# V computed behind the scores with the softmax's 1/sum in it, and experts in whole tiles with marks for their scatters' waits

**Profiler page.** How to read it: one execution, slowest core, us unless ns; L and a number is a source line. 1 busy time by engine, 2 the same in 40 slices (tenths; PEclk the granted TensorE clock), 3 DMA queues, 4 the chain that set the end, 5 groups by cost and what they waited for, 6 DMA issues and landing times. The chain is left out here.

```text
span 1362.5 us, 25368 instructions
## 1 busy us (share of the span) xinstructions
PE 1220.6 (90%) x7814; PEld 711.1 (52%) x7815; DVE 787.6 (58%) x2173; ACT 542.1 (40%) x926; POOL 467.3 (34%) x519
## 2 busy tenths in 40 slices
PE   6999999999999999999999998889899889979980
PEld 4444544444444454454454455666666666656650
DVE  5567676667677676676676666663444444444340
ACT  4345444444434534535534533333333333333320
POOL 1010430431331332242242233554444444434453
PEclk9999999999999999999999999899999999999995
DMA  6111431431341440441341232786777777767765
GB/s 232 47 62 47 172 116 73 157 137 67 140 151 51 140 169 33 140 171 34 137 171 55 87 127 92 228 202 133 141 154 158 151 150 156 151 124 154 158 95 76
DMA packets 64629, 171.79 MB, mean 126 GB/s; under 512 B 7232, under 2 KB 11328, under 8 KB 58432
## 3 DMA queue, kind: packets, MB, share of 16 engines
q0 software_dynamic: 30464, 72.43, 23.9%
q1 hardware_dynamic: 34112, 98.66, 22.1%
HBM read 81.87 MB, written 89.19 MB: 126 GB/s over the span
## 5 line engine op out<-in xcount | busy, mean ns | idle before, releaser
L1520 PE MATMUL ACC<-VV,PR 128*128 128x512 f16 x768 | 181.3, 379 | 41.8 <-DVE PR L1205 41.8
L535 POOL TENSOR_SCALAR ve<-mv 128x4 f32<-128x4 f32 x32 | 6.2, 194 | 561.2 <-DVE mv L842 561.2
L1352 PE MATMUL ACC<-XN,W1H 128*128 128x256 f16 (+1 forms) x1280 | 194.1, 265 | 1.0 <-DVE XN L989 1.0
L1352 PE MATMUL ACC<-XN,W1L 128*128 128x256 f16 (+1 forms) x640 | 160.0, 264 | 0.0
L1352 PE MATMUL ACC<-XTH,WM 128*128 128x512 f16 x512 | 155.9, 381 | 2.8 <-DVE WM L983 2.8
L595 POOL DMA_INDIRECT out_dram<-XTL,token x54 | 84.3, 1560 | 206.6 <-DMA out_dram<-XTL,token 99.0
L1352 PE MATMUL ACC<-WV,XTH 128*128 128x512 f16 x512 | 152.3, 379 | 0.0
L1352 PE MATMUL ACC<-TT,XTH 128*128 128x512 f16 x512 | 152.2, 379 | 0.0
L565 POOL DMA_INDIRECT sorted_x<-X2S,slot x128 | 136.9, 1070 | 42.1 <-issue 36.6
L1520 PEld LDWEIGHTS ACC<-VV,PR 128*128 128x128 f16 x768 | 70.2, 97 | 133.3 <-issue 32.7
L1352 PEld LDWEIGHTS ACC<-XN,W1H 128*128 x1280 | 121.6, 101 | 14.8 <-issue 1.3
(11 more groups left out here) (237 smaller groups left out, 2228.8 us busy)
## 6 DMA issues: line engine op xcount, KB each, us to landing
XBUF<-sorted_x SPq DMA_DIRECT2D x56, 528.0 KB, 6.5
XBUF<-in_x_dram SPq DMA_DIRECT2D x16, 1024.0 KB, 5.8
ADJ<-in_adj_dram SPq DMA_DIRECT2D x16, 1024.0 KB, 7.3
out_dram<-XBUF SPq DMA_DIRECT2D x16, 1024.0 KB, 3.9
wraw<-in_L_ffn_W_dram SPq DMA_DIRECT2D x16, 512.0 KB, 4.3
XBUF<-sorted_x SPq DMA_DIRECT2D x24, 264.0 KB
sorted_x<-X2S,slot POOLq DMA_INDIRECT x128
PR<-in_L_gnn_wq_dram SPq DMA_DIRECT2D x1, 1024.0 KB, 5.7
```

The costliest lines, as they stand in the source:

```text
L535: pool.tensor_scalar(ve[:, q, :], mv[:, q, :, 1], 1.0, EPS, ALU.mult, ALU.add).then_inc(s_ln, 1)
L1352: last = pe.matmul(bank, left(a, k), right(c, k), start=(k == 0 and n == 0), stop=(k == terms - 1 and n == 2))
L1520: mm = pe.matmul(ACC[j][:, :], PR[:, a, k, j * P:(j + 1) * P], VV[:, c, k, :], start=(k == 0 and n == 0), stop=(k == JT - 1 and n == 2))
```

**Starting point.**

| what | value |
|---|---|
| median of 3 runs | 1363.76 us |
| the profiled execution, its span | 1364.23 us, 1362.5 us |
| TensorE matmul busy | 1220.6 us (90%) |
| VectorE, ScalarE, GpSimd busy | 787.6, 542.1, 467.3 us |
| 550 to 650 us, in the graphs: TensorE busy, its clock, DMA share | 94.68 us of 100, 1.00, 0.32 |
| 1050 to 1150 us, in the experts: the same | 90.58 us of 100, 1.00, 0.74 |
| 1250 to 1275 us: the same | 20.21 us of 25, 0.93, 0.67 |
| 1325 to 1362.5 us, the end: the same | 0.46 us of 37.5, 0.54, 0.51 |

**Computes.**

```python
q, k, v = f @ wq, f @ wk, f @ weight              # f = layernorm(x), per graph 512 x 512
alpha = maximum(q @ k.T, 0) * (adj != 0)
alpha = softmax(alpha, axis=1)                    # over the rows n, for each m
x = x + alpha @ v
xf = layernorm(x).reshape(8192, 512)
logits = xf @ Wg                                  # 8 experts
topk_scores, topk_idx = top_k(logits, 2)          # gates: softmax of the two
h = relu(xf @ W1[e])                              # 512 -> 256
y = h @ W2[e]                                     # 256 -> 512
x = x + sum over the two experts of gate * y
```

**Patch.** In each graph the scores follow T, and V follows the scores. The probabilities are kept without the division by their sum; the factor 1/sum is put on the rows of V when its bank is read, with one reciprocal for the four parts. The next graph's first layernorm tiles, the routing and the placing move in the order of ScalarE and VectorE accordingly.

The experts run in 71 whole tiles of 256 rows, 11 of them from the early table. The rows behind the end of an expert in its last tile are padding, and the tiles left over repeat the last one with a factor of zero. Two marks per tile come from the table: the first is set when the expert has changed or the tile is padded or left over, the second when the tile is padded or left over. The scatters wait for the four tiles before only with the first mark, and the second scatter of a tile for its first only with the second mark. The pads are sixteen scatters in place of eight.

```diff
-    NF = (2 * T - E * (ROWS - 1)) // ROWS
-    HALVES = (2 * T + E * (P - 1)) // P - NF * SUB
-    NT = NF + -(-HALVES // SUB)
-    UNITS = SUB * (NT - NF)
-    EARLY = 8
+    NT = (2 * T + E * (ROWS - 1)) // ROWS
+    EARLY = 11
...
-            def pad(e):
+            def pad(h, e):
...
             def rows_early(n):
+                if n > RING:
+                    turn = pool.value_load(TURN[0:1, 0, n:n + 1], min_val=0, max_val=2 * 16)
                 pool.wait_ge(y_first, n + 1)
                 pool.wait_ge(y_second, n + 1)
-                if n > 0:
-                    pool.wait_ge(y_added[(n - 1) % RING], added(n - 1))
+                for back in range(1, min(n, RING - 1) + 1):
+                    if n - back < RING:
+                        pool.wait_ge(y_added[(n - back) % RING], added(n - back))
+                    else:
+                        pool.wait_ge(y_added[(n - back) % RING], added(n - back - RING) + turn)
+                    settle(pool)
                 for s in range(SUB):
                     add(n % RING, s)
 
             def rows_late(i, t):
-                n, q, g = EARLY + ROUND * i + t, (EARLY + t) % RING, t % RING
-                if 0 < g < RING - 1:
-                    turn = pool.value_load(TURN[0:1, bass.ds(slot_of(i, t), 1)], min_val=0, max_val=2 * 16)
+                n, q = EARLY + ROUND * i + t, (EARLY + t) % RING
+                first = pool.value_load(TURN[0:1, 0, bass.ds(slot_of(i, t), 1)], min_val=0, max_val=2 * 16)
+                second = pool.value_load(TURN[0:1, 1, bass.ds(slot_of(i, t), 1)], min_val=0, max_val=16)
                 pool.wait_ge(y_first, n + 1)
                 settle(pool)
                 pool.wait_ge(y_second, n + 1)
                 settle(pool)
-                if g == 0:
-                    pool.wait_ge(y_added[(q - 1) % RING], added_late(i, t - 1))
+                for back in range(1, RING):
+                    pool.wait_ge(y_added[(q - back) % RING], added_late(i, t - back - RING) + first)
                     settle(pool)
-                elif g < RING - 1:
-                    for back in range(1, g + 1):
-                        pool.wait_ge(y_added[(q - back) % RING], added_late(i, t - back - RING) + turn)
-                        settle(pool)
-                else:
-                    for back in range(1, RING):
-                        pool.wait_ge(y_added[(q - back) % RING], added_late(i, t - back))
-                        settle(pool)
                 add(q, 0)
-                if g == RING - 1:
-                    pool.wait_ge(y_added[q], added_late(i, t) - 16)
-                    settle(pool)
+                pool.wait_ge(y_added[q], added_late(i, t - RING) + second)
+                settle(pool)
                 add(q, 1)
...
-                    act.wait_ge(prob_scale, 4 * b + j + 1)
-                    act.activation(PR[:, 0, j, :], EX[:, j % 2, :], ACT.Copy, scale=srs[:, j:j + 1]).then_inc(prob_high, 1)
-
-                for j in range(JT):
+                    act.wait_ge(exp_ready, 4 * b + j + 1)
+                    act.activation(PR[:, 0, j, :], EX[:, j % 2, :], ACT.Copy, scale=SPROB).then_inc(prob_high, 1)
+
+                def v_high_part(j):
                     act.wait_ge(v_psum, 4 * b + j + 1)
-                    act.activation(VV[:, 0, j, :], ACC[j][:, :], ACT.Copy, scale=TO32).then_inc(v_high, 1)
-                    if j == 1 and routed:
-                        x2_t(b - 1, 2)
-                        x2_t(b - 1, 3)
+                    if j == 0:
+                        act.wait_ge(v_scale, b + 1)
+                    act.activation(VV[:, 0, j, :], ACC[j][:, :], ACT.Copy, scale=srs[:, j:j + 1]).then_inc(v_high, 1)
+
+                relu(0)
+                relu(1)
+                exp_and_high(0)
+                if routed:
+                    x2_t(b - 1, 2)
+                    x2_t(b - 1, 3)
+                relu(2)
+                exp_and_high(1)
+                relu(3)
+                exp_and_high(2)
+                exp_and_high(3)
+                v_high_part(0)
+                v_high_part(1)
+                if routed:
+                    gate(b - 1)
+                v_high_part(2)
+                v_high_part(3)
...
+                changed, partial = turned[:, 0, 0:late], turned[:, 1, 0:late]
+                step(dve.tensor_tensor(partial, traw[:, 1:late + 1], traw[:, 0:late], ALU.not_equal))
+                step(dve.scalar_tensor_tensor(out=partial, in0=traw[:, 0:late], scalar=float(E), in1=partial,
+                                              op0=ALU.is_ge, op1=ALU.max))
+                step(dve.tensor_scalar(TURN[:, 1, EARLY:], partial, 16.0, None, ALU.mult))
+                step(dve.tensor_tensor(changed, TAB[:, 0, EARLY:], TAB[:, 0, EARLY - 1:NT - 1], ALU.not_equal))
+                step(dve.tensor_tensor(changed, changed, partial, ALU.max))
+                step(dve.tensor_scalar(TURN[:, 0, EARLY:], changed, float(2 * 16), None, ALU.mult))
...
-                def inverse_sum(j):
-                    dve.wait_ge(exp_ready, 4 * b + j + 1)
-                    dve.reciprocal(srec[:, j:j + 1], ssum[:, j:j + 1]).then_inc(sum_inverse, 1)
-                    dve.wait_ge(sum_inverse, 4 * b + j + 1)
-                    dve.tensor_scalar(srs[:, j:j + 1], srec[:, j:j + 1], SPROB, None, ALU.mult).then_inc(prob_scale, 1)
-
                 def prob_low(j):
                     dve.wait_ge(prob_high, 4 * b + j + 1)
-                    dve.scalar_tensor_tensor(out=PR[:, 1, j, :], in0=EX[:, j % 2, :], scalar=srs[:, j:j + 1],
+                    dve.scalar_tensor_tensor(out=PR[:, 1, j, :], in0=EX[:, j % 2, :], scalar=SPROB,
                                              in1=PR[:, 0, j, :], op0=ALU.mult, op1=ALU.subtract).then_inc(prob_low_ready, 1)
 
-                for j in range(JT):
-                    if j == 2 and not front:
-                        early_table()
+                def inverse_sums():
+                    dve.wait_ge(exp_ready, 4 * (b + 1))
+                    dve.reciprocal(srec[:, :], ssum[:, :]).then_inc(sum_inverse, 1)
+                    dve.wait_ge(sum_inverse, b + 1)
+                    dve.tensor_scalar(srs[:, :], srec[:, :], TO32, None, ALU.mult).then_inc(v_scale, 1)
+
+                def v_low_part(j):
                     dve.wait_ge(v_high, 4 * b + j + 1)
-                    dve.scalar_tensor_tensor(out=VV[:, 1, j, :], in0=ACC[j][:, :], scalar=TO32, in1=VV[:, 0, j, :],
-                                             op0=ALU.mult, op1=ALU.subtract).then_inc(v_low, 1)
-                    if j == 1 and routed:
-                        x2_low(b - 1, 2)
-                        x2_low(b - 1, 3)
-                    if j == 2 and front:
-                        dve.wait_ge(x_loaded[1 - par], 16 * (i + 1 + par))
-                        statistics(b + 1, 1 - par, 0)
+                    dve.scalar_tensor_tensor(out=VV[:, 1, j, :], in0=ACC[j][:, :], scalar=srs[:, j:j + 1],
+                                             in1=VV[:, 0, j, :], op0=ALU.mult, op1=ALU.subtract).then_inc(v_low, 1)
+
+                masked_max(0)
+                masked_max(1)
+                prob_low(0)
+                if routed:
+                    x2_low(b - 1, 2)
+                    x2_low(b - 1, 3)
+                masked_max(2)
+                prob_low(1)
+                masked_max(3)
+                prob_low(2)
+                inverse_sums()
+                prob_low(3)
                 if routed:
                     route(b - 1)
-
-                masked_max(0)
-                masked_max(1)
-                for j in range(JT):
-                    inverse_sum(j)
-                    prob_low(j)
-                    if j + 2 < JT:
-                        masked_max(j + 2)
-
+                v_low_part(0)
+                v_low_part(1)
                 if front:
-                    xt_low(b + 1, 1 - par, [0, 1])
+                    dve.wait_ge(x_loaded[1 - par], 16 * (i + 1 + par))
+                    statistics(b + 1, 1 - par, 0)
                 else:
-                    early_factors()
-                for j in range(JT):
-                    if j == 2 and not front:
-                        rows_low(0, 0)
+                    early_table()
+                v_low_part(2)
+                v_low_part(3)
...
+                def x1(j):
                     dve.wait_ge(attention_psum, 4 * b + j + 1)
                     dve.scalar_tensor_tensor(out=Xt(par, j), in0=ACC[j][:, :], scalar=g_res[:, 0:1], in1=Xt(par, j),
                                              op0=ALU.mult, op1=ALU.add).then_inc(x1_ready, 1)
-                    if j == 1:
-                        if front:
-                            xt_low(b + 1, 1 - par, [2, 3])
-                        if routed:
-                            place(b - 1, 1 - par, i - 1 + par)
-                    if j == 2:
-                        statistics(b, par, 1, range(3))
+
+                if routed:
```

(134 more changed lines are left out.)

86 lines of the change are left out of this document (25 added, 61 removed).

**Outcome.** Change in run time: -4.4%.

The kernel after took 1305.09 us (median of 4 runs, 1302.89 to 1305.64), the kernel before 1364.7 us beside it: a ratio of 0.9561, 95% interval 0.9532 to 0.9589. That is faster by 59.6 us; the forecast was 1312 us in a range of 1280 to 1345 us. Of all the runs told here one was slow, the kernel with the new graphs alone once at 1585.57 us and a granted clock of 0.749 where its others had 0.971 to 0.973, and it is left out; the kernel with the old waits put back ran only once.

What follows compares the result with a forecast made beforehand. The prediction took TensorE to bound the graphs, and TensorE held up by the scatters the experts. Graphs, experts, tail and pads summed to 1364 - 24 - 25 - 5 + 2 = 1312 us, range 1280 to 1345.

Steps and rivals of the forecast that it cites:

- The graphs, 24 us forecast: Sixteen graphs: V's matmuls behind the scores hide the softmax from the attention product, gaining 16 x 1.5 = 24 us.
- the wait left over: Graphs: 1.1 us of TensorE waiting per graph was expected to remain, of 2.6 us each before.
- the order: Graphs: V's 48 matmuls, about 10 us, stand between scores and attention product, and the softmax ends in that time.
- this chain: VectorE behind the last softmax part: routing, two V remainders, statistics, two V remainders, ending about when the attention product asks.
- The experts, 25 us forecast: Experts: marks leave some seven waits, so 71 tiles take 447 us against about 472 us, gaining 25 us.
- The rival: Experts, follow-up runs: halved tiles are slow by themselves, the old waits cost within 6 us; no chance given.
- The price of a tile: Experts: 6.1 us of TensorE when nothing waits, 7.1 each before over five tiles; taken as 6.3 us.
- the multiplication: Experts: 71 tiles at 6.3 us make 447 us, against about 472 us for 850 to 1325 us before.
- More pads, 2 us forecast: Pad scatters: eight more of them cost about 2 us.
- The tail, 32 us forecast: Chained scatters behind the last matmul: 37 us before, stays near 32 as spare tiles are chained; 5 us gained.
- The other side of the forecast, 1400 us,: V remainders stall the attention product (+16 us) and DMA queues hold tiles at 7 us (+21): 1400 us; slower 0.08.

**Why the prediction was right, and where its sizes and its reason were off.**

**The outcome.** The kernel became 59.6 us faster (1364.7 to 1305.09 us) because two waits of TensorE went. In the graphs the attention product no longer waits for the softmax: 41.8 us of idle time there became 0.3 us, and the experts' first transposes start 33.8 us earlier. It took both parts of the change, the V product in between and VectorE's work behind the softmax short enough. In the experts the scatters no longer wait for one another by their place in the ring, and a tile in the steady part takes 6.08 us in place of 7.1 us, so that 71 tiles take less time than 68 did. With the new graphs alone the kernel took 1326.16 us (ratio 0.9721), with the new experts alone 1344.02 us (0.9841), beside 1363.08 us: 36.9 and 19.1 us, which nearly add up.

**The forecast** was 1312 us: 24 us from the graphs, 25 us from the experts, 5 us from the tail of scatters, and 2 us lost to more pads. Direction and sum held, the sum in part by luck: the graphs gave 9.8 us more than forecast and the experts 5.5 us less. Step by step:

- *The graphs, 24 us forecast, 33.8 us measured.* The term that was mis-sized is the wait left over. I had left 1.1 us per graph; measured were 0.56 us, nearly all of it (8.7 us over the sixteen) in the next graph's transposes, which wait for the layernorm as the prediction had said, and 0.3 us in the attention product.
- *Why the graphs gained.* The prediction put the gain down to the order, V's 48 matmuls standing between the scores and the attention product. That is only half of it. With the order alone, 1/sum back in the probabilities, the kernel took 1333.1 us (0.9766), and the graphs had gained 8.7 us. The softmax was hidden, but VectorE has more work behind it: the routing, two of the four V remainders (the low float16 parts of V), the statistics of the next graph's layernorm, and the other two V remainders. The third remainder began 1.8 us later, counted from V's first matmul (12.2 in place of 10.4 us), and the attention product waited 13.7 us for V's remainders and the transposes 17.0 us. The prediction had named this chain as the one that ends about when it is asked for; it had not seen that the 1/sum on V is what keeps it in time. When the four statistics instructions were moved into VectorE's own gaps, the kernel took 1295.29 us with 1/sum in the probabilities and 1292.54 us with it on V. So with V in between, what decides is when VectorE's chain behind the softmax ends; moving the division is one way of ending it in time, and moving the statistics gained more. No run kept the old order and shortened the chain.
- *The experts, 25 us forecast, 19.5 us measured up to the last matmul.* The mechanism held: with the old waits by place put back on the 71 whole tiles, the kernel took 1400.68 us, measured once. The rival, that halved tiles are slow by themselves, fails on the trace of before, where a halved tile that nothing held up took 6.15 us. The prediction says so too, but the 6.08 us that it reads (1130.81 to 1136.89 us) hold a whole tile's matmuls with W1; the halved tile's stand from 1136.89 to 1143.04 us. The price of a tile was right in the steady part (6.08 us; 100 of 100 us busy from 1050 to 1250 us). The step that failed is the multiplication, 71 x 6.3 = 447 us: the phase took 477.9 us, and 497.4 us before, because it begins with the first transposes (828.1 us before) and not at 850 us, and because its start is not steady. In the phase TensorE's idle time fell from 51.3 to 26.3 us, but with three tiles more it was busy for 5.4 us more (451.6 against 446.1 us), and that makes the 19.5 us. Of the idle time left 22.3 us lie before 950 us. There TensorE waits first 7.81 us behind the table, which VectorE computes in one stretch from 830.28 to 844.55 us, then 3.50 us behind the pads:

```profile
845.38 1.94 PE L1414 MATMUL TX<-ident,XBUF 128*128 128x128 f32 x8 [7.81 <-DVE XN L967]
...
881.05 1.16 PE L1414 MATMUL TX<-ident,XBUF 128*128 128x128 f32 x8 [3.50 <-DVE XN L967]
```

- *More pads, 2 us forecast.* Sixteen pad scatters hold GpSimd from 849.08 to 869.38 us, 20.3 us in a row; the eight of before took 10.2 us (886.28 to 896.46). The adds of the tile behind them are issued from 869.38 us on, and VectorE's copy of the row numbers for a later tile waits 7.24 us for them. By itself this was not measured: no run shows the term of 2 us, and what the pads cost of the 5.5 us that the experts missed stays open.
- *The tail, 32 us forecast, 31.7 us measured.* The last expert's padded tile and two tiles left over run their six scatters one behind the other, about 5.6 us each, as the prediction had it.
- *The other side of the forecast, 1400 us,* asked for stalls at V's remainders and for DMA queues that hold the tiles at 7 us. The first showed, and in part, only with the division back in the probabilities (13.7 us of waits for V's remainders, less than the 41.8 us for the softmax). The second did not: the DMA share rose from 0.74 to 0.90 (1050 to 1150 us), and the time of an add from issue to landing stayed at 5.6 us (median; 5.7 before).

That VectorE takes its work strictly in turn shows in the kernel with the new order and the division back in the probabilities: in one graph ScalarE had V's third high part ready at 461.95 us (461.35 plus 0.60), and its remainder began at 465.53 us, behind the statistics. The Trainium skill says the same in "PSUM — Partial Sum Buffer", section "Engine vs sequencer instructions": the queues of ScalarE, VectorE and GpSimdE "are strict FIFO"; the trace agrees, with those 3.6 us.

What the waits of the scatters are for is told by the Trainium skill in "DMA: Bandwidth & Descriptors", section "Rules for kernel authors": an accumulating DMA reads its destination and writes it later, and another write that lands in between is lost, so the earlier DMA's semaphore is to be waited for. No run here lets two adds meet in a row; what the runs show is the price of the waits where the rows cannot meet.

**What to carry to other kernels.**

When a matmul that was waiting is moved behind other work, follow the engine that feeds it further than the wait itself: its queue goes on in order, and what stood behind the old wait may be asked for next. Work that nobody waits for soon, here the next graph's statistics, belongs in the gaps in which that engine waits for another, not ahead of something that TensorE is about to ask for. A wait between scatters that is set by place is worth replacing by one set by the data, even at the price of some padding: three tiles more of 6.08 us cost less than the 1.0 us that each of 68 tiles had waited.

**What was not expected of the hardware.**

The sixteen DMA engines took the faster experts without a longer latency: at a share of 0.90 in place of 0.74 (1050 to 1150 us), the load of a whole tile took 5.0 us from issue to landing in place of 6.5 us (medians of the experts' loads). And in one run waits of TensorE went with a cost beyond their own length: with the scatters' old waits by place put back on the 71 whole tiles, the wait before the tiles' transposes grew by 51.4 us, and the same 7658 matmuls took 28.2 us longer besides (1252.7 against 1224.5 us). The mean granted clock was 0.91 to 0.93, between its levels of 1.2 and 2.4 GHz, from 950 to 1250 us, where TensorE was busy for 84 to 88 us of each 100; the kernel after had 0.99 to 1.00 there, next to full speed. The kernel after shows the same at the start of its experts (820 to 950 us): busy for 110.36 us of 130, at a clock of 0.93. Not every wait goes with it: before, TensorE was busy for 90.58 us of 100 from 1050 to 1150 us, at a clock of 1.00.
